# Decays of the second and third chunk made by one activation, in a Mamba block with eight experts on 8 cores

## The chip, the cores and the metric

The kernel runs on all 8 cores of one Trainium2 chip, one batch element per core: each core takes 512 tokens of width 128 and the same weights. The cores don't exchange anything. The metric is the device time of the slowest core, in microseconds. Each core has TensorE (matmuls), VectorE, ScalarE (activations), GpSimd and the queue of SyncE, which issues most DMAs.

## What is computed

All in float32. Per core, with T = 512 tokens, D = 128, 256 inner channels, 16 states and 8 experts:

```python
xn = layernorm(layernorm(x)) * g + b
xi, z = split(xn @ W_in)                      # 128 -> 2 x 256
xc = silu(causal_conv(xi, taps=4) + conv_b)
dt_lo, B, C = split(xc @ W_xp)                # 8, 16, 16
delta = softplus(dt_lo @ W_dt + dt_bias)      # T x 256
A = -exp(A_log)                               # 256 x 16
for t in range(T):                            # the scan, for each channel and state
    h = h * exp(delta[t] * A) + (delta[t] * xc[t]) * B[t]
    y[t] = sum_over_states(h * C[t])
y = (y + xc * D_skip) * silu(z)
x = x + layernorm(y @ W_out + layernorm(x))
# experts: the two best of eight, computed densely with weights 0 for the others
f = layernorm(x)
w = softmax_of_two_best(f @ W_router + b_router)
m = sum over e of w[e] * (relu(f @ W1[e] + b1[e]) @ W2[e] + b2[e])
x = x + layernorm(m)
```

## The kernel before

The 512 tokens are four chunks of 128. For each chunk there are 8 pairs of states; pair i of the kernel is pair i % 8 of chunk i // 8, so i runs from 0 to 31. A pair passes through these steps, each on its own engine:

- `fill_drive(i)` on TensorE spreads B over the partitions into one of three PSUM banks `vb`; it waits until the scan three pairs back has read that bank. `drive(i)` on VectorE multiplies it by delta*xc.
- `decay(j)` on ScalarE makes exp(delta*A) for one state j (two activations of 128x127, one per half of the channels; 128 of them in all) into one of two slots of `decays`. `first_decay` makes the factors with which a chunk's first token takes the carried state.
- `add_carry(i)` and `scan(i)` on VectorE: the recurrence over 4 x 128 positions in one instruction.
- `multiply_c(i)` on GpSimd multiplies by C; for some pairs (`PAIRED`) `add_pair(i)` adds the two states there. `sum_states(i)` on TensorE adds the result into `ypsum` by transposes: 4 of them, or 2 for a paired i. `pring` has three buffers, so `multiply_c(i)` waits for `sum_states(i-3)`.

At the end of a chunk c follow `gate` (VectorE), `turn_y` (TensorE, then ScalarE), `project_out` (TensorE), `residual`, `deviation_out`, `add_input`, `deviation_in`, `experts_input` (VectorE and ScalarE in turn), `turn_f` (TensorE, then ScalarE) and `router`. Only then can the chunk's experts start: per expert two halves of `layer1` (TensorE), two `relu` (ScalarE, two activations each), two halves of `layer2` (TensorE) and one `add_expert` (VectorE). That is 64 halves of `layer1` and 64 of `layer2`, each of two matmuls. `layer1` of the third expert of a chunk needs a bank that the first expert's `relu` has read, and `layer2` of an expert needs `opsum`, which the expert before leaves free with `add_expert`.

The first chunk also needs the rest of the projections: `conv_in`, `gate_in`, `x_dbl` and `time_steps` on TensorE work for the chunks 1 to 3 while chunk 0 is scanned; `silu`, `gate_silu` and `step_size` on ScalarE read them, with a table load ahead of each kind of function. `keep_busy` on TensorE (`keep`, six times) multiplies zeros into a free bank.

The order of the work on each engine is written out by hand as tables: `TENSOR`, `SCALAR`, `VECTOR` and `GPSIMD` give each step its place, and each engine runs its steps by that place, in order, waiting on semaphores. `JOINT` names a chunk whose decays are made together with those of the next chunk by one activation. Its value is 4 here, a chunk that doesn't exist, so all decays are made chunk by chunk. `slot` says in which of the two slots a chunk's decays lie.

```python
def slot(c):
    return (c + JOINT) % 2
```

SyncE's queue issues in this order: C of chunk 0, half of W1, C of chunk 1 (once `split_xdbl` has stored it), the rest of W1, half of W2, C of chunk 2 (once `multiply_c(7)` is done), the rest of W2, C of chunk 3.

## Time and profile before

| | |
|---|---|
| median of 3 runs | 126.08 us (125.53 to 126.13) |
| profiled execution, device time | 126.35 us |
| its span, slowest core (core 6) | 124.5 us |
| spans of the other cores | 122.9 to 123.9 us |
| TensorE busy on core 6 | 110.0 us (88%) |
| ScalarE busy | 97.7 us (78%) |
| VectorE busy | 95.0 us (76%) |
| GpSimd busy | 77.7 us (62%) |

All times below are microseconds from the start of core 6's span, unless a core is named. A busy time that adds up an engine's instructions counts overlaps once; an instruction's own duration can be longer than the distance to the next one's start, since neighbours overlap. A matmul of float32 appears as two records, so "x4" on TensorE is two matmuls. What a timeline row has in brackets is the idle time of the engine ahead of the row and the instruction that ended it.

### The profile page before, as it was taken

How to read it: one execution, taken by the hardware profiler on the slowest of the kernel's cores; microseconds unless marked ns; L12 is line 12 of the kernel's file. 1: busy time of each engine (PE TensorE's matmuls, PEld its weight loads, DVE VectorE, ACT ScalarE, POOL GpSimd, SP SyncE). 2: the span in 40 equal slices, each digit the busy share in tenths (PEclk: the TensorE clock that was granted, in tenths of full speed). 3: DMA queues.
4: the chain of work that ended last, by engine and by line, in shares of the span. 5: the costliest groups of instructions: out<-in, count | busy, mean ns of one | idle time of the engine just before them, and what ended most of it. 6: DMA issues, size and time to landing. Idle time of an engine off the chain costs nothing.

```text
span 124.5 us, 2614 instructions; the slowest of 8 cores (122.9 to 124.5 us)
## 1 busy us (share of the span) xinstructions
PE 110.0 (88%) x792; PEld 99.7 (80%) x792; DVE 95.0 (76%) x245; ACT 97.7 (78%) x335; POOL 77.7 (62%) x129
## 2 busy tenths in 40 slices
PE   5387999799488998989999999999998999999960
PEld 5175846665366897989999999999997999999960
DVE  3557689998967999999999998999998554313451
ACT  2576899995986999999999789979995348749721
POOL 5014939969598589999999899586976001630000
PEclk9999999999655799999999999999999999999999
DMA  3540198700499999803600000000000000000200
GB/s 84 133 149 0 14 173 271 268 1 8 88 268 232 315 228 309 252 7 95 242 0 11 0 0 0 0 5 0 0 0 5 0 0 5 0 5 0 63 0 21
DMA packets 6685, 10.12 MB, mean 81 GB/s; under 512 B 1560, under 2 KB 3216, under 8 KB 6672
## 3 DMA queue, kind: packets, MB, share of 16 engines
q1 hardware_dynamic: 6252, 9.83, 28.6%
q10 hardware_dynamic: 420, 0.14, 0.4%
q8 instruction: 6, 0.10, 0.3%
q14 instruction: 7, 0.06, 0.1%
HBM read 9.67 MB, written 0.29 MB: 80 GB/s over the span
## 4 chain that ended last, share of the span: by engine, by line
PE 69%; DVE 12%; ACT 5%; POOL 4%; issue 3%; DMA 3%; ACTq 1%; DVEq 0%; POOLq 0%
PE opsum L954 19%; PE hpsum L937 17%; PE ypsum L872 8%; DVE hst L1143 5%; PE hpsum L734 3%; PE ypsum L954 3%; PE vb L937 3%; DMA rows<-in_L_attn_ln_b 3%; POOL pring L509 3%; PE vb L849 3%; PE work L789 2%; ACT decays L624 2%; PE work L896 2%; DVE vb L1117 1%; PE work L894 1%
## 5 line engine op out<-in xcount | busy, mean ns | idle before, releaser
L509 POOL TENSOR_TENSOR pring<-hst,cb 128x512 f32<-128x512 f32 x32 | 40.7, 1276 | 6.7 <-DVE hst L1143 6.1
L624 ACT ACTIVATE decays<-delta,Amat 128x127 f32<-128x127 f32 x128 | 39.9, 394 | 0.0
L1143 DVE TENSOR_TENSOR_SCAN hst<-decays,vb 128x512 f32<-128x512 f32 x32 | 38.2, 1210 | 0.9 <-ACT decays L624 0.8
L672 ACT ACTIVATE hb<-hpsum,late_cols 128x128 f32<-128x128 f32 x112 | 32.3, 368 | 4.0 <-PE hpsum L937 3.7
L954 PE MATMUL opsum<-w,hb 128*128 128x128 f32 x224 | 31.4, 277 | 0.5 <-DVE acc L1198 0.5
L937 PE MATMUL hpsum<-xft,w 128*128 128x128 f32 x224 | 30.3, 276 | 0.0
L954 PEld LDWEIGHTS opsum<-w,hb 128*128 128x128 f32 x224 | 28.0, 192 | 1.0 <-DVE acc L1198 0.9
L937 PEld LDWEIGHTS hpsum<-xft,w 128*128 128x128 f32 x224 | 27.7, 192 | 0.0
L1117 DVE TENSOR_TENSOR vb<-du,vb 128x512 f32<-128x512 f32 x32 | 21.1, 681 | 0.2 <-PE vb L849 0.2
L872 PE MATMUL ypsum<-ident,pring 128*128 128x128 f32 x104 | 17.0, 292 | 1.1 <-POOL pring L509 0.6
L872 PEld LDWEIGHTS ypsum<-ident,pring 128*128 128x128 f32 x104 | 13.3, 151 | 2.3 <-POOL pring L509 0.9
L1198 DVE SCALAR_TENSOR_TENSOR acc<-opsum,wr,acc 128x128 f32<-128x128 f32 x28 | 9.7, 348 | 7.0 <-PE opsum L954 4.1
L849 PE MATMUL vb<-xd,pick 128*128 128x256 f32 x32 | 12.5, 412 | 2.7 <-DVE hst L1143 2.2
L849 PEld LDWEIGHTS vb<-xd,pick 128*128 128x128 f32 x32 | 6.5, 214 | 5.0 <-DVE hst L1143 3.4
L516 POOL TENSOR_TENSOR pring<-pring 128x256 f32<-128x256 f32 x12 | 8.8, 730 | 0.7
L470 POOL TENSOR_SCALAR ex<-lg,mx 128x8 f32<-128x8 f32 x4 | 1.3, 316 | 11.2 <-DVE mx L1175 11.2
L762 PE MATMUL hpsum<-xnT,wconv 128*128 128x384 f32 x16 | 7.1, 575 | 0.0
L422 POOL TENSOR_TENSOR wconv<-win,conv_raw 128x128 f32<-128x128 f32 x8 | 4.0, 536 | 3.2 <-DVE xn L1051 3.2
L731 PE MATMUL vb<-ident 128*128 128x64 f32 x18 | 4.6, 430 | 1.5 <-POOL ident L397 1.5
L440 POOL TENSOR_SCALAR dskip<-xc,late_cols 128x128 f32<-128x128 f32 x8 | 4.8, 611 | 1.2 <-ACT xc L579 1.2
L731 PEld LDWEIGHTS vb<-ident 128*128 128x128 f32 x18 | 4.1, 325 | 1.8 <-POOL ident L397 1.5
L672 ACT ACTIVATE hb<-vb,late_cols 128x128 f32<-128x128 f32 x16 | 4.7, 380 | 0.1
(139 smaller groups left out, 151.0 us busy)
## 6 DMA issues: line engine op xcount, KB each, us to landing
cb<-c_dram SPq DMA_DIRECT2D x6, 512.0 KB, 6.5
w<-in_L_ffn_W SPq DMA_DIRECT2D x2, 1024.0 KB, 9.8
cb<-c_dram SPq DMA_DIRECT2D x4, 256.0 KB, 6.3
conv_raw<-in_L_attn_conv_w SPq DMA_DIRECT2D x1, 512.0 KB, 4.3
out_x<-xo SPq DMA_DIRECT2D x4, 64.0 KB, 1.6
xs<-in_L_attn_x SPq DMA_DIRECT2D x1, 192.0 KB, 4.0
win<-in_L_attn_W_in ACTq DMA_DIRECT2D x1, 128.0 KB, 2.9
wz<-in_L_attn_W_in SPq DMA_DIRECT2D x1, 128.0 KB, 4.3
```

Source lines behind the costliest of these rows:

```text
L509: pool.tensor_tensor(pring[:, i % RP, :, :, :], hst[:, 2 * p:2 * p + 2, :, :], cb[:, c % CBUF, 2 * p:2 * p + 2, :].unsqueeze(2).broadcast_ ...
L516: pool.tensor_tensor(pring[:, i % RP, 0, :, :], pring[:, i % RP, 0, :, :], pring[:, i % RP, 1, :, :], ALU.add).then_inc(p_ready, 1)
L624: act.activation(decays[:, slot(c), n, h, 1:P], delta[:, h, c * P + 1:(c + 1) * P], ACT.Exp, scale=Amat[:, h, n:n + 1]).then_inc(exp_done, 1)
L672: last = act.activation(hb[:, i % HID, f, :], hidden_bank(c, e)[:, f * P:(f + 1) * P], ACT.Relu, bias=late_cols[:, B1C + u:B1C + u + 1])
L731: pe.matmul(bank[:, 0:P // 2], ident[:, :], ident[:, 0:P // 2], start=True, stop=True)
L849: pe.matmul(vb_flat[i % VB][:, DI:2 * DI], pick[:, p:p + 1].broadcast_to([XR, P]), xd[:, :, span(c)], start=True, stop=True).then_inc(b_fi ...
L872: last = pe.matmul(ypsum[:, h * P:(h + 1) * P], pring[:, i % RP, s, h, :], ident[:, :], is_transpose=True, start=False, stop=(p == NP - 1 ...
L937: last = pe.matmul(hidden_bank(c, e)[:, f * P:(f + 1) * P], w1[:, e, f * P:(f + 1) * P], xft[:, c, :], start=(f == 0), stop=(f == FC - 1), ...
L954: last = pe.matmul(bank[:, 0:D], hb[:, i % HID, f, :], w2[:, e, f, :], start=(f == 0), stop=(f == FC - 1), skip_group_check=True)
L1117: dve.tensor_tensor(v, du[:, :, span(c)].unsqueeze(1).broadcast_to([P, 2, NH, P]), spread.unsqueeze(2).broadcast_to([P, 2, NH, P]), ALU.mu ...
L1143: dve.tensor_tensor_scan(hst[:, 2 * p:2 * p + 2, :, :].rearrange("p s h t -> p (s h t)"), decays[:, slot(c), 2 * p:2 * p + 2, :, :].rearra ...
L1198: dve.scalar_tensor_tensor(out=acc[:, c, :], in0=expert_bank(c, e)[:, 0:D], scalar=wr[:, c, e:e + 1], in1=acc[:, c, :], op0=ALU.mult, op1= ...
```

## The change

`JOINT` becomes 1: each decay of chunk 1 is one activation of 128x2x127 which writes both slots, the decay of chunk 1 into slot 0 and that of chunk 2 into slot 1. The 64 activations of 128x127 for the chunks 1 and 2 become 32 of 128x2x127. Chunk 0's decays now lie in slot 1, so a joint decay of pair p waits for the scan of pair p of chunk 0. The places for decays 32 to 47 in the table no longer issue anything. All four tables are new. No other code differs; the entries `split_b1`, `later_input`, `diagonals`, `turn_later` and `copy_later`, and those of `keep` from the seventh on, issue nothing in either kernel. All lines after the tables are one line lower in the file.

```diff
-JOINT = 4
+JOINT = 1
...
-    'keep': [32, 33, 34, 36, 37, 38, 39, 40, 41, 47, 48, 49],
+    'keep': [20, 21, 29, 37, 38, 45, 46, 49, 50, 51, 52, 53],
...
-    'decay': [0, 1, 2, 3, 4, 5, 6, 7, 8, 9, 10, 11, 12, 13, 14, 15, 22, 24, 25, 26, 29, 30, 31, 33, 34, 36, 37, 38,
+    'decay': [0, 1, 2, 3, 4, 5, 6, 7, 8, 9, 10, 11, 12, 13, 20, 21, 22, 24, 25, 26, 27, 28, 30, 31, 32, 34, 36, 37,
...
```

The code that the new value of `JOINT` selects is in both kernels (numbers of the kernel before: lines 619 to 622):

```python
both = delta[:, h, c * P:(c + 2) * P].rearrange("p (c t) -> p c t", c=2)
act.activation(decays[:, :, n, h, 1:P], both[:, :, 1:P], ACT.Exp, scale=Amat[:, h, n:n + 1]
               ).then_inc(exp_done, 1)
```

First place: ScalarE in the first chunk. `decays` are the decays, `xc` the result of silu, `gz` the gate, `delta` the step sizes. Before:

```order
L624 ACTIVATE decays<-delta,Amat 128x127 x32
L577 ACT_TABLE_LOAD
L579 ACTIVATE xc<-hpsum,cols 128x384 x2
L584 ACTIVATE gz<-opsum 128x512
L584 ACTIVATE gz<-hpsum 128x512
L587 ACT_TABLE_LOAD
L600 ACTIVATE delta<-hpsum,late_cols 128x384
L600 ACTIVATE delta<-opsum,late_cols 128x384
L603 ACT_TABLE_LOAD
L624 ACTIVATE decays<-delta,Amat 128x127 x2
```

Now:

```order
L625 ACTIVATE decays<-delta,Amat 128x127 x28
L578 ACT_TABLE_LOAD
L580 ACTIVATE xc<-hpsum,cols 128x384 x2
L585 ACTIVATE gz<-opsum 128x512
L585 ACTIVATE gz<-hpsum 128x512
L588 ACT_TABLE_LOAD
L601 ACTIVATE delta<-hpsum,late_cols 128x384
L601 ACTIVATE delta<-opsum,late_cols 128x384
L604 ACT_TABLE_LOAD
L625 ACTIVATE decays<-delta,Amat 128x127 x4
L622 ACTIVATE decays<-delta,Amat 128x2x127 x2
```

Four decays of chunk 0 moved behind the step sizes.

Second place: ScalarE from the first `a_first` of chunk 1 to `xft`, the step behind which the router and the experts of chunk 0 stand. Before:

```order
L631 ACTIVATE a_first<-Amat,delta 128x16 x2
L624 ACTIVATE decays<-delta,Amat 128x127 x6
L631 ACTIVATE a_first<-Amat,delta 128x16 x2
L644 ACTIVATE yg<-work 128x256
L624 ACTIVATE decays<-delta,Amat 128x127 x6
L553 ACTIVATE rsc<-mvc 128x1
L555 ACTIVATE rsc<-rsc 128x1
L624 ACTIVATE decays<-delta,Amat 128x127 x4
L553 ACTIVATE rsc<-mvc 128x1
L555 ACTIVATE work<-rsc 128x1
L624 ACTIVATE decays<-delta,Amat 128x127 x6
L648 ACTIVATE xft<-work 128x128
```

Now (the two rows of `a_first` and its first two joint decays stand just ahead):

```order
L622 ACTIVATE decays<-delta,Amat 128x2x127 x10
L645 ACTIVATE yg<-work 128x256
L622 ACTIVATE decays<-delta,Amat 128x2x127 x6
L632 ACTIVATE a_first<-Amat,delta 128x16 x2
L622 ACTIVATE decays<-delta,Amat 128x2x127 x2
L554 ACTIVATE rsc<-mvc 128x1
L556 ACTIVATE rsc<-rsc 128x1
L622 ACTIVATE decays<-delta,Amat 128x2x127 x4
L554 ACTIVATE rsc<-mvc 128x1
L556 ACTIVATE work<-rsc 128x1
L622 ACTIVATE decays<-delta,Amat 128x2x127 x4
L649 ACTIVATE xft<-work 128x128
```

Before, 24 single decays stood between the last table load and `xft`; now 4 single and 28 joint ones stand there.

Third place: TensorE ahead of the first `layer1` (`hpsum<-xft,w`). `hpsum<-idle,ident` is `keep_busy`, `ypsum<-ident,pring` is `sum_states`, `vb<-xd,pick` is `fill_drive`. Before:

```order
L849 MATMUL vb<-xd,pick 128x256
L734 MATMUL hpsum<-idle,ident 128x256 x3
L849 MATMUL vb<-xd,pick 128x256
L734 MATMUL hpsum<-idle,ident 128x256 x3
L901 MATMUL work<-ident,xf 128x128
L859 MATMUL ypsum<-ident,dskip 128x128 x2
L872 MATMUL ypsum<-ident,pring 128x128 x2
L905 MATMUL work<-wrt,xft 128x8
L849 MATMUL vb<-xd,pick 128x256
L937 MATMUL hpsum<-xft,w 128x128 x4
```

Now:

```order
L860 MATMUL ypsum<-ident,dskip 128x128 x2
L735 MATMUL hpsum<-idle,ident 128x256 x2
L873 MATMUL ypsum<-ident,pring 128x128 x8
L850 MATMUL vb<-xd,pick 128x256 x2
L873 MATMUL ypsum<-ident,pring 128x128 x4
L735 MATMUL hpsum<-idle,ident 128x256
L902 MATMUL work<-ident,xf 128x128
L850 MATMUL vb<-xd,pick 128x256
L906 MATMUL work<-wrt,xft 128x8
L938 MATMUL hpsum<-xft,w 128x128 x12
```

The sums of the pairs 9, 10 and 11 and the fills of the pairs 14 and 15 moved ahead of the first `layer1`, three of the six `keep_busy` went further forward, and the first three experts' `layer1` now stand in one block.

## Rows read from the trace of the kernel before

**Rows 1.** The page: busy times, granted clock in 40 slices, costliest groups.

```profile
PE 110.0 (88%) x792; PEld 99.7 (80%) x792; DVE 95.0 (76%) x245; ACT 97.7 (78%) x335; POOL 77.7 (62%) x129
...
PEclk9999999999655799999999999999999999999999
...
L1143 DVE TENSOR_TENSOR_SCAN hst<-decays,vb 128x512 f32<-128x512 f32 x32 | 38.2, 1210 | 0.9 <-ACT decays L624 0.8
```

**Rows 2.** Stretches of core 6: length, busy PE, PEld, DVE, ACT, POOL, clock, DMA.

```profile
45.00:60.00 15.00, 14.09 (x120) 13.21 (x119) 14.85 (x35) 14.36 (x54) 14.36 (x22) 1.00 0.63 182
60.00:90.00 30.00, 30.00 (x271) 29.97 (x270) 28.61 (x77) 27.93 (x108) 25.64 (x43) 1.00 0.04 16
```

**Rows 3.** Timeline of ScalarE, chunk 0 and after: start, length, what, idle ahead.

```profile
15.45 9.44 ACT L624 ACTIVATE decays<-delta,Amat 128x127 f32<-128x127 f32 x32
...
26.21 1.05 ACT L579 ACTIVATE xc<-hpsum,cols 128x384 f32<-128x384 f32 x2
...
29.36 0.60 ACT L584 ACTIVATE gz<-hpsum 128x512 f32<-128x512 f32 x1 [1.62 <-PE hpsum L778]
...
31.27 0.58 ACT L600 ACTIVATE delta<-hpsum,late_cols 128x384 f32<-128x384 f32 x1
...
33.64 0.69 ACT L624 ACTIVATE decays<-delta,Amat 128x127 f32<-128x127 f32 x2
...
37.78 0.38 ACT L644 ACTIVATE yg<-work 128x256 f32<-128x256 f32 x1 [0.90 <-PE work L886]
...
40.51 0.20 ACT L553 ACTIVATE rsc<-mvc 128x1 f32<-128x1 f32 x1 [0.61 <-DVE mvc L1038]
...
44.10 0.26 ACT L648 ACTIVATE xft<-work 128x128 f32<-128x128 f32 x1
...
46.00 1.11 ACT L672 ACTIVATE hb<-hpsum,late_cols 128x128 f32<-128x128 f32 x4
```

**Rows 4.** Groups of ScalarE by line and shape: busy, mean ns of one, idle ahead.

```profile
L593 ACT ACTIVATE delta<-opsum,late_cols 128x128 f32<-128x128 f32 x2 | 0.6, 363 | 0.5 <-PE opsum L797 0.5
```

**Rows 5.** The chain that ended last, in order of time: start, length, what.

```profile
45.01 0.89 PE hpsum L937 x8
45.90 0.12 PE vb L849
46.02 0.43 PE ypsum L872 x4
...
120.38 0.36 DVE acc L1198
```

**Rows 6.** Timeline of TensorE: start, length, what, idle ahead.

```profile
38.30 0.76 PE L894 MATMUL work<-xh,ident 128*128 128x128 f32 x2 [0.56 <-ACT yg L644]
...
39.93 2.55 PE L734 MATMUL hpsum<-idle,ident 128*128 128x256 f32 x6
...
42.44 1.46 PE L734 MATMUL hpsum<-idle,ident 128*128 128x256 f32 x6
...
49.61 0.38 PE L849 MATMUL vb<-xd,pick 128*128 128x256 f32 x1 [0.51 <-DVE hst L1143]
...
53.30 0.44 PE L872 MATMUL ypsum<-ident,pring 128*128 128x128 f32 x2 [0.41 <-POOL pring L516]
...
96.04 0.71 PE L954 MATMUL opsum<-w,hb 128*128 128x128 f32 x4 [0.49 <-DVE acc L1198]
```

**Rows 7.** Stretches of one microsecond of core 6, columns as in rows 2.

```profile
32.00:33.00 1.00, 0.00 (x0) 0.00 (x0) 0.96 (x2) 0.98 (x2) 0.60 (x1) 0.50 0.27 94
...
42.00:43.00 1.00, 1.00 (x6) 0.86 (x5) 1.00 (x2) 0.97 (x6) 0.00 (x0) 0.93 1.06 311
```

**Rows 8.** Timeline of VectorE, scans and drives.

```profile
16.86 2.36 DVE L1143 TENSOR_TENSOR_SCAN hst<-decays,vb 128x512 f32<-128x512 f32 x2 [0.61 <-ACT decays L624]
19.13 1.27 DVE L1117 TENSOR_TENSOR vb<-du,vb 128x512 f32<-128x512 f32 x2
...
54.17 1.21 DVE L1143 TENSOR_TENSOR_SCAN hst<-decays,vb 128x512 f32<-128x512 f32 x1
```

More of the change, by code:

```diff
@@ L42 @@
-    'turn_y': [29, 83, 136, 189],
-    'project_out': [30, 86, 139, 192],
-    'turn_f': [42, 99, 152, 201],
-    'router': [45, 102, 155, 204],
-    'turn_weights': [64, 120, 170, 217],
-    'output_biases': [68, 123, 173, 220],
[7 rows of a table removed]
+    'fill_drive': [0, 1, 2, 5, 8, 9, 11, 18, 22, 23, 30, 33, 34, 42, 43, 48, 61, 67, 68, 77, 82, 88, 91, 103, 109,
+                   112, 125, 129, 141, 146, 156, 161],
+    'conv_in': [3, 4, 10, 12],
+    'gate_in': [6, 17],
+    'x_dbl': [16],
+    'time_steps': [19],
@@ new lines @@
+    'turn_later': [28],
+    'keep': [20, 21, 29, 37, 38, 45, 46, 49, 50, 51, 52, 53],
+    'skip': [7, 36, 86, 145],
+    'sum_states': [13, 14, 15, 24, 25, 26, 27, 31, 39, 40, 41, 44, 62, 72, 74, 78, 89, 98, 101, 106, 114, 115, 130,
+                   133, 147, 150, 157, 158, 175, 182, 183, 184],
+    'turn_y': [32, 83, 136, 187],
+    'project_out': [35, 90, 139, 190],
+    'turn_f': [47, 104, 155, 199],
+    'router': [54, 110, 159, 202],
+    'turn_weights': [65, 122, 172, 217],
+    'output_biases': [69, 126, 176, 220],
[6 rows of a table added]
@@ L74 @@
-    'deviation_o': [137, 144, 157, 168],
+    'decay': [0, 1, 2, 3, 4, 5, 6, 7, 8, 9, 10, 11, 12, 13, 20, 21, 22, 24, 25, 26, 27, 28, 30, 31, 32, 34, 36, 37,
+              39, 40, 42, 43, 46, 47, 48, 49, 56, 57, 58, 59, 60, 61, 63, 64, 65, 68, 69, 70, 71, 72, 73, 74, 75, 76,
+              77, 83, 84, 87, 88, 100, 101, 107, 114, 127],
+    'silu': [14, 15],
+    'gate_silu': [16, 17],
+    'step_size': [18, 19],
+    'first_decay': [23, 33, 81],
+    'turn_y': [29, 78, 110, 135],
+    'deviation_out': [35, 85, 115, 137],
@@ L85 @@
-    'gate': [30, 64, 99, 135],
-    'residual': [33, 70, 106, 139],
-    'add_input': [36, 73, 109, 141],
-    'experts_input': [39, 75, 112, 142],
-    'top_two': [42, 83, 115, 145],
-    'softmax': [50, 89, 121, 146],
-    'add_expert': [57, 62, 67, 72, 77, 80, 85, 88, 95, 97, 104, 107, 111, 114, 117, 123, 129, 134, 136, 138, 140,
-                   143, 144, 147, 149, 150, 151, 154, 156, 157, 158, 159],
-    'output_stats': [133, 137, 148, 160],
-    'output': [152, 153, 155, 161],
+    'split_xdbl': [19],
@@ L95 @@
+    'gate': [31, 66, 104, 135],
+    'residual': [38, 75, 111, 140],
+    'add_input': [41, 80, 114, 142],
+    'experts_input': [43, 84, 118, 144],
+    'top_two': [47, 88, 122, 145],
+    'softmax': [54, 96, 127, 147],
+    'add_expert': [59, 63, 70, 73, 78, 81, 89, 97, 100, 105, 109, 112, 115, 120, 124, 128, 133, 134, 137, 141, 143,
+                   146, 148, 149, 150, 151, 152, 156, 157, 158, 159, 161],
+    'output_stats': [138, 139, 155, 162],
+    'output': [153, 154, 160, 163],
 }
 GPSIMD = {
-    'diagonals': [4, 10, 13, 14, 22, 23, 24, 25, 26, 31, 32, 81, 85, 88, 91, 92],
```

77 lines of the change are left out of this document (31 added, 46 removed), and 13 rows, old and new, of the table TENSOR.

## The prediction, made before the changed kernel was run

> **What bounds the kernel now.** I read the busy times first [rows 1]: TensorE is busy 88% of the span, ScalarE and VectorE 78% and 76%. Such shares are averages, so the stretches come next [rows 2]. From 45 to 60 TensorE is idle 0.9 us, from 60 to 90 not at all. The chain of waits gives the ends of this dense part: the first `layer1` starts at 45.01, the last matmul has ended when `add_expert` starts at 120.38 [rows 5]. So the time is three terms: when `layer1` starts, the matmul work that is left then, and what TensorE loses by waiting behind that point; its last wait before was at 96.04 [rows 6]. A faster ScalarE counts only where it moves one of the three. Its own timeline [rows 3] comes last: it shows what stands ahead of `xft` at 44.10, behind which the router and the experts of chunk 0 wait.
>
> **The price of a joint decay.** Thirty-two single ones in a row take 9.44 us, so 0.295 us from start to start [rows 3]. For the columns, compare two activations of `delta` with the same operands: 128x384 takes 0.58 us [rows 3], 128x128 0.363 us [rows 4], so 0.22 us for 256 columns, and 127 more columns are 0.109 us. A joint decay takes 0.404 us and replaces two of 0.295: 0.186 us saved, 32 times, 6.0 us of ScalarE. Bounds: no cost for the columns (0.295) and nothing saved (0.59). I take 0.404, since both parts of it come from measured rows.
>
> **First term: when `layer1` starts.** Four single decays of chunk 0 leave the place ahead of silu: 4 x 0.295 = 1.18 us. Silu, at 26.21 before, comes at 25.03. That holds only if `conv_in` is ready. TensorE's last part of it now stands behind `fill_drive(6)`, which needs scan 3. VectorE makes three drives, then three scans from 16.86, where it waited 0.61 us for decays anyway [rows 8], then two drives and scan 3, which ends at 22.7 (two scans end 2.3 us behind their start and two drives 1.2, so 1.14 and 0.59 each; rows 8). The rest of `conv_in` and its fill are 1.6 us behind that: 24.3. So ScalarE's earlier silu carries through: `x_dbl`, the gate that waited 1.62 us for TensorE, the step sizes and the table loads all move by 1.18, and the decays that began at 33.64 begin at 32.46 [rows 3].
>
> From there to `xft` ScalarE took 10.46 us: 24 single decays are 7.08, waits 0.90 and 0.61 [rows 3], the other activations (`a_first`, `yg`, four small ones) the remaining 1.87. Now the stretch holds 4 single decays (1.18), 28 joint ones (28 x 0.404 = 11.31) and the same 1.87: 14.36 us. The two waits are covered, because `gate`, `project_out` and `residual` come some 0.5 to 1 us ahead of the place at which ScalarE reaches them. So `xft` is at 46.82. The half of the saving that belongs to chunk 2 comes too early here: ScalarE pays for it before it is needed. `layer1` followed `xft` after 0.91 us, one `fill_drive` of 0.12 and its pipeline included [rows 3, 5]; the fill now stands ahead of the router, so 0.7 us, and **`layer1` starts at 47.5, 2.5 us later**. If a joint decay cost 0.295, it would be 28 x 0.109 = 3.1 us earlier and VectorE's order would bind, near 46; at 0.59 it would start at 52.7.
>
> **Second term: the work left.** Ahead of `layer1` there now also stand the sums of the pairs 9, 10 and 11 (10 is paired: 4 + 2 + 4 transposes, 0.43 us for two of them in the chain's row of x4, so 1.1 us) and two fills of 0.12 [rows 5]: 1.34 us less is left. The other matmuls are the same ones. To know what the stretch from 45.01 to 120.38 held, I add the work at the full rate: 128 halves of 0.447 us (0.89 us for two, rows 5) are 57.2; sums 7.7, fills 2.2, and skips, projections, turns, routers and biases some 6.0, by the same rates: 73.1 of 75.4 us. **Before, TensorE lost 2.3 us; now 71.8 us of work is left.**
>
> **Third term: what is lost by waiting.** The idle times that the timeline shows are 0.51, 0.41 and 0.49 [rows 6], 1.4 in all; the rest of the 2.3 us is the pipeline that fills again behind each (two transposes take 0.44 instead of 0.22 at 53.30), about 0.25 per wait. In the changed order I find three waits. ScalarE goes on after `xft` with four joint decays (1.62), a small one, and two `relu` (four activations, 1.11 us, rows 3): ends at 49.8, and `layer1` of the third expert needs them. TensorE has four halves until then, to 49.3: 0.5 + 0.25 lost. `layer2` of the third expert needs `add_expert` of the second, which VectorE has behind scans 16 and 17: about 0.35 + 0.25. `turn_y` of chunk 1 comes 0.15 before the gate. Sum 1.5 us. Where the wait at 96.04 was (0.49 + 0.25), VectorE has one `add_expert` fewer ahead of scan 31, while TensorE reaches `turn_y` of chunk 3 with two halves fewer done; I give this place 0 to 0.7 and take 0.3. Total 1.8 us against 2.3.
>
> VectorE is as full as TensorE until 90 [rows 2], so it could take over. By the changed order scan 16 starts at about 54.1, as before (54.17, rows 8), so it neither gains nor loses. Here lies why so much freed ScalarE time buys so little: behind 50 nothing waits long for ScalarE. Its decays ended only 0.8 us of VectorE's idle time in the whole span [rows 1].
>
> Other moves cost nothing that I can find. C of chunk 1 is stored 1.18 us earlier. C of chunk 2 and the second half of W2 queue behind `multiply_c(7)`, which comes some 2 us later, and are used only behind 57; the cover is that slack of several microseconds.
>
> **The sum.** 47.5 + 71.8 + 1.8 = 121.1 against 120.4: +0.7 us. The tail behind the last matmul is the same. The profiled execution took 126.35 with this span of 124.5, 1.85 us around it; the median of the three runs is 126.08, 0.27 lower, and the +0.7 goes on the median: **126.8 us**. What a measurement of this kernel can tell from no change is about 0.5%, 0.63 us, so the forecast lies just on that bound.
>
> **Rival one: the clock is at its lower level when `layer1` starts.** The granted clock was 0.50, which is 1.2 GHz, in the stretch 32 to 33 in which TensorE was idle, and came back to 2.4 GHz in 42 to 43 [rows 7], after TensorE had worked without a break from 38.30 [rows 6]. At the lower clock the three `keep_busy` took 2.55 us, at the full one 1.46 [rows 6]. In the new order TensorE has gaps of 1 to 2 us between 32 and 36.5 and again between 44 and 47.5, and only one `keep_busy` near the end. If the clock is low at 47.5 and comes back as late as it did there (42.1 against 38.3), 3.8 us go at half rate: 1.9 us lost, of which the 0.75 at the first relu is covered. 126.8 + 1.15 = 128.0. Against it: after the first gaps the matmuls at half rate fill 39 to 43 again, which would bring the clock back as before. It decides from the point at which the gaps behind 44 are enough to lower it.
>
> The Trainium skill, page "TensorE: Matmul & The Clock Gate", section "HAM oscillation — how this bites in real kernels", speaks against this change: idle stretches between bursts of matmuls make the chip lower the array's clock, so that every next burst starts cold. The trace agrees for the stretch at 32 [rows 7]. By that rule the burst at 47.5 starts cold and the sum is this rival's; by the rows alone it need not.
>
> **Rival two, the other side: nothing is lost behind `layer1`.** With ScalarE free of 32 activations behind 50, every `relu` comes as soon as its matmul ends, and the waits of the third term vanish: 47.5 + 71.8 = 119.3, that is 1.1 us less than before, 125.0 us. For it: 128 relu activations follow 32 decays instead of 66. Against it: two of the three waits before were for VectorE's scans and sums, not for ScalarE [rows 6]. A joint decay of less than 0.404 us would help the same way. With half of these waits gone it is 126.1.
>
> **Rival three: the joint form saves nothing** (0.59 us each, by a cost per row of its two-row pattern). `layer1` at 52.7: about +5 us, 131. No row shows such a form; nothing in the rows of longer activations hints at it.
>
> **How the numbers follow.** Forecast (+0.4 to +1.1): 0.46, split evenly by the bound of 0.63 us. Clock: 0.20, slower. Rival two, from -1.1 to +0.3: 0.30, of which 0.16 is faster by over 0.5% and 0.14 within. Rival three: 0.04. So faster 0.16, same 0.37, slower 0.47. The range goes from halfway into rival two, 125.4, to the clock's case with half a microsecond of further waits, 128.5; outside are some 0.1 below and 0.1 above.
>
> **What the changed profile would show.** Joint decays at 0.40 us from start to start, about 0.50 each by their own length. Silu at 25.0, the decays behind the step sizes at 32.5, `xft` on ScalarE at 46.8, the first `layer1` at 47.5. Busy time of ScalarE down by 6 us, to 91.7. The wait of the second block of `layer1` for `relu`, 0.5 us. A granted clock of 1.00 from 44 on; if rival one holds, 0.5 in 46 to 51 and matmuls there at twice the time. I am wrong if `layer1` starts before 46.5 or after 48.5, or if TensorE has over 1 us of new idle time between 60 and 120.

## The result and the profile after

| | before | changed |
|---|---|---|
| median | 125.88 us (125.53 to 126.13, 4 runs) | 128.22 us (128.10 to 128.56, 4 runs) |
| profiled execution, its slowest span (core 6 in both) | 126.35, 124.5 us | 128.56, 126.7 us |
| other cores | 122.9 to 123.9 us | 123.5 to 126.2 us |
| first `layer1` by the timeline, all cores | 43.3 to 44.9 | 46.6 to 48.6 |

The changed kernel is slower: ratio 1.0187 (1.0154 to 1.0220). The forecast was 126.8, with 125.4 to 128.5 as its range. The direction and the range held; the size was 1.4 us too small. In some executions one die, sometimes both, ran at a lower clock whatever the kernel and took several per cent longer: ratios and core medians leave these out (five of the six of `b_keep_w1`, five of the twelve of `a_keep_w1c`), and so do the medians with a star, while the other medians are over all executions.

The page of the changed kernel, its first lines and one group; line numbers are one higher than before:

```profile
PE 111.0 (88%) x792; PEld 101.0 (80%) x792; DVE 94.1 (74%) x245; ACT 92.7 (73%) x303; POOL 77.3 (61%) x129
...
PEclk9999999999589975699999999999999999999999
...
L622 ACT ACTIVATE decays<-delta,Amat 128x254 f32<-128x254 f32 x32 | 13.4, 493 | 0.0
```

ScalarE lost 5.0 us of busy time, TensorE gained 1.0, although it does the same matmuls [rows 1]. The clock's line shows why, a lower clock, and where: before it had one dip, at a quarter of the span; now it has two, and the second one (7, 5, 6, at 44 to 54 us) lies where the experts of chunk 0 begin.

ScalarE's timeline answers to rows 3:

```profile
15.19 8.27 ACT L625 ACTIVATE decays<-delta,Amat 128x127 f32<-128x127 f32 x28
...
24.77 1.05 ACT L580 ACTIVATE xc<-hpsum,cols 128x384 f32<-128x384 f32 x2
...
27.93 0.60 ACT L585 ACTIVATE gz<-hpsum 128x512 f32<-128x512 f32 x1 [1.61 <-PE hpsum L779]
...
32.20 1.27 ACT L625 ACTIVATE decays<-delta,Amat 128x127 f32<-128x127 f32 x4
...
34.58 4.07 ACT L622 ACTIVATE decays<-delta,Amat 128x254 f32<-128x254 f32 x10
39.03 0.38 ACT L645 ACTIVATE yg<-work 128x256 f32<-128x256 f32 x1 [0.38 <-PE work L887]
...
47.78 0.28 ACT L649 ACTIVATE xft<-work 128x128 f32<-128x128 f32 x1 [0.96 <-PE work L902]
```

The first decay starts 0.26 us earlier than before in this execution (15.19 against 15.45), so each forecast place is read 0.26 lower. Silu: 24.77 forecast, 24.77 measured. Decays behind the step sizes: 32.20 and 32.20. Ten joint decays take 4.07 us, the last one's own length 0.49 included: 3.58 / 9 = 0.398 us from start to start, 0.404 forecast. The forecast leaves the measured path only at `yg` (0.38 us of wait) and at `xft`, which waits 0.96 us for TensorE's turn: 47.78 instead of 46.56.

Why TensorE is late there stands in its own timeline, core 6 first (`ypsum<-ident,pring` are the sums of the states, `hpsum<-idle,ident` is `keep_busy`):

```profile
41.59 0.82 PE L873 MATMUL ypsum<-ident,pring 128*128 128x128 f32 x6
44.44 0.44 PE L873 MATMUL ypsum<-ident,pring 128*128 128x128 f32 x2 [2.03 <-POOL pring L517]
...
45.67 1.00 PE L873 MATMUL ypsum<-ident,pring 128*128 128x128 f32 x4 [0.56 <-POOL pring L510]
46.46 1.06 PE L735 MATMUL hpsum<-idle,ident 128*128 128x256 f32 x2
...
48.55 4.88 PE L938 MATMUL hpsum<-xft,w 128*128 128x128 f32 x24
```

And core 4 of the same execution:

```profile
41.93 1.28 PE L873 MATMUL ypsum<-ident,pring 128*128 128x128 f32 x6
43.44 0.44 PE L873 MATMUL ypsum<-ident,pring 128*128 128x128 f32 x2 [0.23 <-POOL pring L517]
...
46.62 2.03 PE L938 MATMUL hpsum<-xft,w 128*128 128x128 f32 x16
49.07 1.16 PE L938 MATMUL hpsum<-xft,w 128*128 128x128 f32 x8 [0.42 <-ACT hb L673]
...
53.29 0.71 PE L955 MATMUL opsum<-w,hb 128*128 128x128 f32 x4 [0.36 <-DVE acc L1199]
```

The stretches of the two cores, columns as in rows 2. Core 6:

```profile
40.00:44.00 4.00, 2.41 (x19) 2.02 (x17) 3.92 (x11) 3.97 (x13) 3.92 (x5) 1.00 1.02 290
44.00:46.00 2.00, 1.00 (x6) 0.80 (x7) 1.96 (x6) 1.97 (x8) 2.00 (x4) 0.96 0.72 167
46.00:48.00 2.00, 1.95 (x8) 1.37 (x6) 1.05 (x3) 1.04 (x5) 1.75 (x2) 0.50 1.01 384
```

Core 4:

```profile
40.00:44.00 4.00, 3.77 (x17) 2.97 (x15) 3.85 (x13) 3.97 (x13) 3.92 (x5) 0.64 1.01 223
44.00:46.00 2.00, 1.43 (x9) 1.02 (x8) 2.00 (x4) 1.97 (x7) 1.98 (x3) 1.00 0.88 127
```

Core 6 was at the full clock from 36 to 44. Its sums ran fast, so it then stood idle for 2.03 us until GpSimd had pair 10, and for another 0.56 for pair 11; shortly before 46 the clock fell to 1.2 GHz, and the sum of pair 11, the `keep_busy`, the turn, the router and all 24 records of the first three experts' `layer1` ran at half rate. Core 4 was at the lower level for most of 40 to 43. There the same six transposes took 1.28 us instead of 0.82 and the `keep_busy` ahead of them took longer too, so TensorE had almost no gap (0.23 us) and was back at 2.4 GHz at 44. The core that was slow there came out ahead: layer1 at 46.62 and a span of 123.5 us against 48.55 and 126.7.

GpSimd also delivered pair 10 a microsecond earlier on core 4 (43.44 against 44.44). That this alone didn't close the gap is seen on two cores that got the pair at nearly the same time: core 2, at the full clock, at 43.81 after 1.92 us of idle time, and core 5, at the lower level in 40 to 42:

```profile
43.66 0.44 PE L873 MATMUL ypsum<-ident,pring 128*128 128x128 f32 x2 [0.20 <-POOL pring L517]
```

The slowest cores had a second stretch at the lower clock, earlier. Core 6, at 0.57 in 32 to 36 (core 0, with 1.00 there, takes 1.47 us for twelve such transposes):

```profile
32.11 3.60 PE L873 MATMUL ypsum<-ident,pring 128*128 128x128 f32 x16
...
36.30 0.70 DVE L1118 TENSOR_TENSOR vb<-du,vb 128x512 f32<-128x512 f32 x1 [1.00 <-PE vb L850]
36.91 1.21 DVE L1144 TENSOR_TENSOR_SCAN hst<-decays,vb 128x512 f32<-128x512 f32 x1
...
38.26 1.27 POOL L510 TENSOR_TENSOR pring<-hst,cb 128x512 f32<-128x512 f32 x1 [0.84 <-issue]
```

The fill of pair 8 stands behind these sums and a `keep_busy`, so its drive waits 1.00 us, its scan ends at 38.12, and GpSimd, idle for 0.84 us, multiplies pair 8 at 38.26. From there to the transposes of pair 10 it is 6.2 us on core 6, core 4 and core 0 alike: the lower clock of 32 to 36 makes the pairs 10 and 11, and with them the turn, late.

The view of cores, clock and span (mean clock of the whole span), shows three of the cores:

```profile
core 2: 123.8 us, clock 0.992
...
core 4: 123.5 us, clock 0.978
...
core 6: 126.7 us, clock 0.960
```

The cores 2, 4 and 5 start `layer1` at the full clock and end at 123.5 to 123.8 us. The cores 0 and 7 start it at half and end at 125.0. The cores 1, 3 and 6 start it at half too, had the lower clock in 32 to 35 as well, and end at 126.0 to 126.7. Counted from an equal start of the first decay (it differs by 0.6 us between cores), the three groups end at 123.5, 125.0 and 126.0 to 126.2: the cold `layer1` is worth 1.5 us of a core's span, the earlier stretch 0.9 to 1.2 more. The cores exchange nothing, so the slowest of eight sets the time, and a fall that some cores escape still costs in full.

The chain of waits of core 6, answering to rows 5:

```profile
46.67 0.85 PE hpsum L735 x2
...
48.70 4.73 PE hpsum L938 x24
...
122.57 0.36 DVE acc L1199
```

The end of the dense part moved from 120.38 to 122.57, 2.19 us, which is the growth of the span (2.2).

### The profile page after: what moved, and what is told of

Same layout as the page of the kernel before. It is cut to its first block, busy times and chain, and to the rows that moved or that the text cites. A ratio compares the mean times of both kernels' runs of the same rounds, so it can differ in the third digit from the quotient of the medians.

```text
span 126.7 us, 2583 instructions; the slowest of 8 cores (123.5 to 126.7 us)
## 1 busy us (share of the span) xinstructions
PE 111.0 (88%) x792; PEld 101.0 (80%) x792; DVE 94.1 (74%) x245; ACT 92.7 (73%) x303; POOL 77.3 (61%) x129
## 4 chain that ended last, share of the span: by engine, by line
PE 76%; DVE 8%; POOL 5%; issue 4%; DMA 2%; ACT 2%; DVEq 0%; POOLq 0%; ACTq 0%
PE hpsum L938 21%; PE opsum L955 20%; PE ypsum L873 10%; PE hpsum L763 4%; POOL pring L510 4%; PE vb L850 3%; PE ypsum L955 3%; PE vb L938 3%; DMA xs<-in_L_attn_x 2%; PE work L790 2%; DVE hst L1144 2%; PE work L897 1%; DVE conv L1067 1%; PE hpsum L735 1%; PE hpsum L750 1%
## 5 line engine op out<-in xcount | busy, mean ns | idle before, releaser
L938 PE MATMUL hpsum<-xft,w 128*128 128x128 f32 x224 | 31.8, 288 | 0.0
L938 PEld LDWEIGHTS hpsum<-xft,w 128*128 128x128 f32 x224 | 29.3, 204 | 0.0
L625 ACT ACTIVATE decays<-delta,Amat 128x127 f32<-128x127 f32 x64 | 19.7, 404 | 0.0
L850 PE MATMUL vb<-xd,pick 128*128 128x256 f32 x32 | 11.6, 391 | 2.2 <-DVE hst L1144 2.2
L622 ACT ACTIVATE decays<-delta,Amat 128x254 f32<-128x254 f32 x32 | 13.4, 493 | 0.0
L763 PEld LDWEIGHTS hpsum<-xnT,wconv 128*128 128x128 f32 x16 | 3.8, 253 | 2.3 <-issue 1.8
## 6 DMA issues: line engine op xcount, KB each, us to landing
win<-in_L_attn_W_in ACTq DMA_DIRECT2D x1, 128.0 KB, 3.3
wz<-in_L_attn_W_in SPq DMA_DIRECT2D x1, 128.0 KB, 5.7
```

The lines of the kernel that those rows point to most:

```text
L622: act.activation(decays[:, :, n, h, 1:P], both[:, :, 1:P], ACT.Exp, scale=Amat[:, h, n:n + 1]).then_inc(exp_done, 1)
L625: act.activation(decays[:, slot(c), n, h, 1:P], delta[:, h, c * P + 1:(c + 1) * P], ACT.Exp, scale=Amat[:, h, n:n + 1]).then_inc(exp_done, 1)
L763: last = pe.matmul(hpsum[h][:, 0:REST], wconv[:, k, h * P:(h + 1) * P], xnT[:, k + P:k + T], start=(k == 0), stop=(k == TAPS - 1))
L850: pe.matmul(vb_flat[i % VB][:, DI:2 * DI], pick[:, p:p + 1].broadcast_to([XR, P]), xd[:, :, span(c)], start=True, stop=True).then_inc(b_fi ...
L938: last = pe.matmul(hidden_bank(c, e)[:, f * P:(f + 1) * P], w1[:, e, f * P:(f + 1) * P], xft[:, c, :], start=(f == 0), stop=(f == FC - 1), ...
```

## The experiments

Theory A: the lower clock at the first `layer1` makes most of the loss. Theory B: the later start itself (28 joint decays ahead of `xft`) makes it. Theory C came up on the way: C of chunk 1 lands late on single cores. Beside each median stands that of the kernel before on the same chip. "Core median" is the median span over all eight cores of a kernel's executions: it tells what a typical core does, while the time is that of the slowest one. For the kernel before it is 123.3 us over 85 executions, for the changed one 124.5.

### Is it the clock?

`b_keep0` is the kernel before without `keep_busy`:

```diff
-KEEP = 6
+KEEP = 0
```

> The kernel before without its six keep_busy. Theory clock: the clock that fell at 32 has not come back when layer1 starts at 45, some 3.8 us of it run at half rate, and the time rises by 1 to 2 us to 127 to 128. Theory late start: the keep_busy are only load, xft comes no later without them, and the time stays within 0.4 us of 126.0.

127.89 us against 126.2, ratio 1.0134 (1.0089 to 1.0180). `layer1` starts at 43.2 to 44.4, as before, but at half clock on all cores, and some of them stay there until 48 to 50. Core 5, TensorE's timeline and a stretch:

```profile
44.16 1.91 PE L937 MATMUL hpsum<-xft,w 128*128 128x128 f32 x8
```

```profile
44.00:46.00 2.00, 2.00 (x10) 2.00 (x11) 1.26 (x7) 1.05 (x4) 1.72 (x5) 0.50 1.06 256
```

Eight records take 1.91 us instead of 1.05. So a cold `layer1`, with no change of order, is worth 1.7 us.

`a_keep_gaps` is the changed kernel with eleven `keep_busy`, five of them put into the gaps ahead of the pairs 10 and 11:

```diff
-KEEP = 6
+KEEP = 11
...
-    'keep': [20, 21, 29, 37, 38, 45, 46, 49, 50, 51, 52, 53],
+    'keep': [20, 21, 29, 37, 38, 41, 41, 41, 41, 44, 45],
```

> The changed kernel with five more keep_busy (matmuls of zeros) in TensorE's two gaps ahead of the first layer1: four ahead of the sum of pair 10 (gap of 2.03 us), one ahead of the sum of pair 11 (0.56 us). Nothing else moves. Theory clock (the loss is the lower clock in which the first layer1 start): the clock stays at 1.00 through 44 to 52 on core 6, xft comes at about 46.7 instead of 47.78, layer1 starts at 47.4 instead of 48.70 and its first 24 records take 3.2 us with the wait for relu instead of 4.73; the time falls by 2 to 2.5 us to about 126. Theory late start (the loss is that ScalarE makes chunk 2's decays ahead of xft): layer1 still starts at 47.4 or later, the time falls by 0.5 us at most, to about 127.8.

127.32 us against 126.2, ratio 1.0063 (1.0025 to 1.0100), core median 123.85. The clock is 1.00 from 44 on on all eight cores of the profiled execution, and seven of them have spans of 123.1 to 124.0. Core 6 has 125.4, for another reason (theory C, below). The time of theory A, about 126, was missed.

`a_keep_moved` has the same number of `keep_busy` as the changed kernel, six, at other places:

```diff
-    'keep': [20, 21, 29, 37, 38, 45, 46, 49, 50, 51, 52, 53],
+    'keep': [20, 21, 41, 41, 41, 44, 46, 49, 50, 51, 52, 53],
```

> The changed kernel with its own six keep_busy at other places and none added: two behind the step sizes as in it, three in the gap ahead of the sum of pair 10, one ahead of the sum of pair 11 (before they were ahead of fill 10, behind the skip term and ahead of turn_f). Theory clock: what counts is that the gap is filled; the clock is at 1.00 when layer1 starts on most cores, 126.8 to 127.6. Theory load (only more matmuls help): the clock still falls ahead of layer1 and the time stays at 128.2.

127.53 us against 126.17*, ratio 1.0114 (1.0070 to 1.0158), core median 123.4. Seven cores end at 123.1 to 124.0, all at the full clock when `layer1` starts; core 6, whose C came 1.8 us late, at 125.6. So it isn't the number of fillers but their place. Both kernels take back 0.9 to 1.6 us of the 2.3, and on a typical core 0.65 to 1.1; the interval of `a_keep_gaps` lies clear of the changed kernel's, that of `a_keep_moved` just touches it.

### What do the joint form and the later start cost?

`b_joint` has the order of before and only the joint form:

```diff
-JOINT = 4
+JOINT = 1
```

> The kernel before with JOINT = 1 alone, its own orders kept: the 32 decays of chunk 1 become joint ones at their places, those of chunk 2 go away. 24 joint ones stand ahead of xft, 0.109 us dearer each: xft 1.1 to 2.6 us later (1.5 us of waits ahead of it can cover a part), layer1 at 46.3 to 47.6. Theory late start: the time rises by as much as the start, 1.2 to 2.5 us, whatever the clock shows. Theory clock: 0.8 to 1.5 us if the clock is at 1.00 when layer1 starts, and 2 us or more only on cores that show 0.5 there.

127.27 us against 126.2, ratio 1.0088 (1.0057 to 1.0119), core median 124.8. ScalarE on core 6:

```profile
42.72 2.48 ACT L621 ACTIVATE decays<-delta,Amat 128x254 f32<-128x254 f32 x6
45.10 0.25 ACT L648 ACTIVATE xft<-work 128x128 f32<-128x128 f32 x1
```

Here (2.48 - 0.49) / 5 = 0.398 us again, now in another order. `xft` comes at 44.07 to 45.10 against 42.54 to 44.10, the clock is 1.00 at `layer1` on all cores, and still the time grows by 1.1 us: theory B has a part of its own.

`b_keep_more` gives the kernel before the same eleven `keep_busy`, in its own gaps, to have a partner for `a_keep_gaps`:

```diff
-KEEP = 6
+KEEP = 11
...
-    'keep': [32, 33, 34, 36, 37, 38, 39, 40, 41, 47, 48, 49],
+    'keep': [21, 21, 23, 23, 23, 32, 33, 34, 36, 37, 38],
```

> The kernel before with five more keep_busy in the gaps of TensorE between 30.9 and 33.3 (two behind the step sizes' matmuls, three behind the fill of pair 9); the six others stay. Theory clock: the clock doesn't fall at 32 on any core; the sums of the pairs 5 to 7, that took 2.6 us at half rate, take 1.3, so gate, yg and xft come about 1 us earlier on the slow cores, and the time falls by 0.5 to 1.2 us to about 125.0. Theory late start: also faster, but only by what xft moves. If nothing is gained, ScalarE's decays bind xft even without its two waits of 0.90 and 0.61 us.

126.52 us against 126.2, ratio 1.0027 (1.0006 to 1.0048): no gain, where about 125.0 was expected, although the dip of the clock at 32 to 42 is gone on six cores of the profiled execution and begins only at 37 on two, and the core median fell to 122.7. So the kernel before, too, lost about 0.6 us on a typical core to its clock. Typical cores of the two orders, each with eleven fillers, differ by 123.85 - 122.7 = 1.15 us. This isn't yet the price of the later start alone: here the five new fillers stand in the gaps ahead of 33, in `a_keep_gaps` only in those behind 41, and its cores 1 and 5 are at 0.50 in 32 to 34.

### Why the slowest core doesn't follow

In both kernels with eleven fillers one or two cores stay behind. The chain of core 6 in `a_keep_gaps`:

```profile
27.29 1.52 DMA c_dram<-xdc
...
29.21 10.06 DMA cb<-c_dram
...
39.34 1.27 POOL pring L510
```

The load of C for chunk 1 takes 10.06 us there, and GpSimd stands for 2.3 us. `b_keep_more` shows the same on core 1 (9.46 us; 2.3 of wait) and core 7 (1.8), `a_keep_moved` on core 6 (1.8). In the kernel before the waits for it were 0 to 1.1 us. In the changed kernel no core's GpSimd waited for C: each began chunk 1 0.14 us behind the scan of pair 8, which it needs as well. The weights W1 and W2 are issued right behind that load. Four kernels make SyncE's queue wait for it first:

```diff
             load_c(1)
+            sp.wait_ge(c_loaded[1], 32)
             load_w1(1)
```

> The kernel before with the five more keep_busy and with SyncE's queue waiting until C of chunk 1 has landed before it issues the next half of W1 (one line more). Theory: on the cores of 124.2 to 124.8 us the kernel with the keep_busy alone lost 1 to 2 us because C of chunk 1 shared the DMA engines with W1 and W2 and landed late (GpSimd waited 1.8 and 2.3 us for it in the profile). With the queue's wait no core waits for C, every core ends at 121.8 to 122.8 and the time is 124.0 to 124.8. Rival: the late C comes from the other cores' traffic, not from this core's own queue; then the time stays at 126.3 to 126.7. A third: W2 is then late and TensorE waits for it at its first layer2, which costs 1 us or more.

> The changed kernel with the five more keep_busy and the queue's wait for C. With the clock and the late C both taken away, what is left is the changed order itself. Theory clock and C: the time is 125.3 to 126.0 (the undisturbed cores of the run with the keep_busy alone ended at 123.1 to 124.0), no worse than the kernel before. Theory late start: its undisturbed cores are still 1.5 us or more behind those of the kernel before given the same two aids, because layer1 starts at 46.2 to 47 there and at 42.2 to 43 here.

> The kernel before with the queue's wait alone. In its profile GpSimd waited at most 1.1 us for C, on cores that were not the slowest, since the lower clock held the others up more. Expected: 0 to 0.4 us less than before, 125.7 to 126.2; with more gain the late C was a part of the time before as well.

> The changed kernel with the queue's wait alone. Theory clock: the first layer1 still meet the lower clock on several cores, the time falls by 0.8 us at most (what GpSimd waited for C on the cores 1, 3 and 6), to 127.4 to 128.2. Theory late C (the transfer is the main cause and the clock falls only because TensorE idles for it): the clock stays up on most cores and the time falls to 126.5 or less.

| kernel | median, before | ratio | core median |
|---|---|---|---|
| `b_keep_more_c` | 129.14, 126.08 | 1.0202 (1.0121 to 1.0282) | 122.8 |
| `a_keep_gaps_c` | 126.71, 126.08 | 1.0051 (1.0024 to 1.0077) | 123.8 |
| `b_c` | 126.24, 126.08 | 1.0019 (0.9997 to 1.0042) | 123.55 |
| `a_c` | 128.07, 126.08 | 1.0160 (1.0135 to 1.0185) | 125.0 |

`a_c`, without more fillers, still starts `layer1` cold on five cores, although C has landed on all of them by 35.8 and GpSimd needs it only at 36.8 or later: the late C isn't what lowers the clock there. The two kernels with more fillers missed the times that theory C gave them. In `a_keep_gaps_c` the slowest core of the profile, core 2 with 125.3 us, had C by 35.40; it was at the lower clock in 32 to 37, and GpSimd began chunk 1 at 38.44, behind a late scan. In `b_keep_more_c` the typical core is as fast as in `b_keep_more`, but W2 now comes late. TensorE's waits on its core 3:

```profile
PE opsum L955 <- DMA w<-in_L_ffn_W: 1.9, 1, 1.9
```

The clock falls again there, and the slowest span of its executions is 127.2 in the median.

Four kernels issue both weights early, once C of chunk 0 is there and ahead of the store of chunk 1's C:

```diff
+            sp.wait_ge(c_first[3], 16)
+            load_w1(1)
+            load_w2(0)
             store_c(1)
             load_c(1)
-            load_w1(1)
-            load_w2(0)
```

> The kernel before with the five more keep_busy, and with the second half of W1 and the first half of W2 issued early, as soon as C of chunk 0 has landed (about 20), ahead of the store and load of C of chunk 1. They then move while the DMA engines are idle (24 to 30 in the profile of before), so C of chunk 1 has the engines nearly to itself and W2 isn't late either. Theory: no core waits for C or W2, all cores end at 121.8 to 122.8, the time is 124.0 to 124.8, below both kernels. Rival: the rest of the spread comes from transfers of other cores and the time stays above 125.5.

> The changed kernel with its five more keep_busy and the same early weights. Clock and transfers no longer disturb it, so this is the price of the changed decays and orders by themselves. Its undisturbed cores ended at 123.1 to 124.0 so far: time 125.3 to 126.0. Against the kernel before with the same aids (124.0 to 124.8) that is 1 to 1.5 us of the order itself; if the two come out equal, the order costs nothing and the clock was all.

> The kernel before with the early weights alone. The lower clock still holds the slow cores up at 33 to 42: 125.5 to 126.1, at most 0.6 us less than before. Theory that the transfers are a main cost of the kernel before too: 125.2 or less.

> The kernel before with JOINT = 1, its orders kept, with the five more keep_busy and the early weights: the joint decays alone, without clock or transfers. In the run with JOINT alone xft came at 44.1 to 45.1 (before: 42.5 to 44.1) and layer1 to the last matmul took 74.3 (75.4 before). Expected: 0.5 to 1.2 us above the kernel before with the same aids, so 124.8 to 125.8.

127.77 to 128.46 us against 125.94, ratios of 1.0159 to 1.0171, whatever the order and the fillers; all four missed what was expected. The chain of core 1 of `b_keep_w` shows why:

```profile
28.57 5.59 DMA c_dram<-xdc
...
34.58 9.17 DMA cb<-c_dram
...
43.81 1.26 POOL pring L510
```

The small store that took 1.5 us takes 5.59 behind the two loads of weights (3.2 to 6.1 us on the other cores and kernels of this group whose chains show it), and the load of C follows it: GpSimd starts chunk 1 at 43.81.

Last, only W1 goes ahead, at its own wait, and W2 stays behind chunk 1's C:

```diff
+            sp.wait_ge(c_first[3], 16)
+            load_w1(1)
             store_c(1)
             load_c(1)
-            load_w1(1)
+            sp.wait_ge(c_loaded[1], 32)
             load_w2(0)
```

The wait on `c_loaded` is only in the two kernels whose names end in `c`.

> The kernel before with the five more keep_busy and only the second half of W1 issued early, once C of chunk 0 has landed; half of W2 stays behind C of chunk 1. With W1 and W2 both early the store of C, 24 KB, took 5.6 us instead of 1.5 behind them. Now 2 MB instead of 3 move ahead of it and should be through by 25 to 26, and C of chunk 1 shares the engines with 1 MB instead of 2. Theory: GpSimd waits for C at most 0.5 us, W2 is in time, cores end at 121.8 to 123, the time is 124.0 to 125.2. Rival: the transfers of all eight cores together are the limit, some core is always late, and the time is 126 or more.

> The changed kernel with its five more keep_busy and the same early half of W1. If no core is disturbed by clock or transfers, this is the price of the changed order itself: 125.3 to 126.0, 1 to 1.5 us above the kernel before with the same aids if the late start counts, equal to it if the clock was all.

> The kernel before with eleven fillers and W1 of layer 1 early, W2 of layer 0 right behind chunk 1's C without a wait. Theory: its time is 125.1 to 125.8 us, at or under the kernel before, with GpSimd waiting up to 1.5 us for C on one or two cores; rival (the late C is worth more than the clock gives back): 126.3 to 127.

> The kernel before with eleven fillers in TensorE's gaps, the weights W1 of layer 1 issued early (after the first states), and W2 of layer 0 issued only once chunk 1's C has landed. If the late transfer of C on single cores is what holds the slowest core (theory), GpSimd waits at most 0.5 us for chunk 1's C on every core, all cores stand at full clock from 32 us on, and the time is 124.5 to 125.3 us, 0.6 to 1.2% under the kernel before. If the wait only moves W2 (rival), TensorE waits for W2's last piece by 1 us or more on some core and the time is 126 to 129.

> The changed kernel with the same fillers' number in its own gaps and the same orders of the weights. Theory: layer 1 starts at 46.2 to 47.2 at full clock on every core, and the time is 126.0 to 126.5 us, about 1.2 us over the same aids in the kernel before: the price of the later start alone. Rival (the changed order gives the start back behind it once nothing is late): within 0.4 us of the other kernel of this call, 124.8 to 125.5.

| kernel | median, before | ratio | core median |
|---|---|---|---|
| `b_keep_w1` | its one execution: 125.28 | | 122.6 |
| `a_keep_w1` | 127.24, 126.17* | 1.0091 (1.0053 to 1.0129) | 124.05 |
| `b_keep_w1_again` | 125.79, 125.99 | 1.0006 (0.9983 to 1.0030) | 122.8 |
| `b_keep_w1c` | 125.38, 125.99 | 0.9944 (0.9918 to 0.9971) | 122.45 |
| `a_keep_w1c` | 127.19*, 125.99 | 1.0070 (1.0036 to 1.0105) | 123.85 |

`b_keep_w1c` lies below the kernel before by its ratio, though less than expected: GpSimd still waits 0.9 and 1.1 us for C on the cores 1 and 7. The page of its slowest core, 7, shows a full clock throughout, and the chain of that core what is late:

```profile
30.53 8.23 DMA cb<-c_dram
...
38.85 10.91 DMA w<-in_L_ffn_W
```

The load of C still takes 8.23 us on this core, though W2 isn't under way yet and the core's own DMA engines were busy for a share of only 0.14 in 30 to 32 and 0.10 in 36 to 38 (0.73 to 0.75 between). W2's 10.91 us end just at TensorE's need (0.27 us of wait). All spans lie between 122.0 and 123.5.

The changed order with eleven fillers and these orders of the weights is at 1.0070: 1.0070 / 0.9944 = 1.0127, or 1.6 us, on the slowest core, and 1.4 us on a typical one. `a_keep_w1c` expected 126.0 to 126.5 and missed that. Its cores 1 and 6 have spans of 125.4 and 125.7. Core 1, where SyncE issues W2 only once C has landed:

```profile
35.23 0.80 SPq L355 DMA_DIRECT2D w<-in_L_ffn_W  x1
```

```profile
36.55 0.70 DVE L1120 TENSOR_TENSOR vb<-du,vb 128x512 f32<-128x512 f32 x1 [1.72 <-PE vb L852]
37.16 1.22 DVE L1146 TENSOR_TENSOR_SCAN hst<-decays,vb 128x512 f32<-128x512 f32 x1
...
38.51 1.27 POOL L512 TENSOR_TENSOR pring<-hst,cb 128x512 f32<-128x512 f32 x1 [1.56 <-issue]
```

C was there at 35.23, so the 1.56 us that GpSimd loses aren't for C. TensorE was at 0.50 from 32 to 37 on this core and on core 6, filled pair 8 late, and its scan ended at 38.38, 1.6 us later than on core 3. This is the clock again, in a stretch to which no run of the changed order added fillers. It shows in the times too: in the three of the seven undisturbed executions in which no core's mean clock is at 0.96, the time is 125.83, 126.24 and 126.37 us; in the four others it is 127.19 to 127.63. (`a_keep_gaps_c` divides the same way: 126.18 to 126.52, and 126.91 to 127.31 with a core at 0.96 or 0.97.) In the profiled executions of the changed order with more fillers, the six cores with a mean clock of 0.959 (`a_keep_w1c` 1 and 6, `a_keep_gaps_c` 2, `a_keep_w1` 6 and 7, `a_keep_w` 3) all had the clock at 0.50 in 32 to 36. By this division the later start has some 0.5 to 1.0 of the 1.6 us between the two orders (125.83 to 126.37 against 125.38), and the rest is clock.

An undisturbed core of it, TensorE of core 3 (lines two higher):

```profile
43.23 0.44 PE L875 MATMUL ypsum<-ident,pring 128*128 128x128 f32 x2 [0.26 <-POOL pring L519]
...
48.78 1.16 PE L940 MATMUL hpsum<-xft,w 128*128 128x128 f32 x8 [0.42 <-ACT hb L675]
```

The fillers close the gap of 2 us ahead of pair 10 to 0.26. `layer1` starts at 46.33 on this core and ends it at 123.2 us. The cores of `b_keep_w1c` start it at 42.4 to 43.4, and those of them that had the full clock and no wait for C, and whose first decay starts within 0.1 us of this core's, end at 122.0 to 122.6. About 4 us of later start thus end as 0.6 to 1.2 us. From the first `layer1` to the last group of matmuls, core 4 of `b_keep_w1c` needs 74.4 us (42.38 to 116.74) and this core 71.6 (46.33 to 117.96): 2.7 us come back, of which 1.34 are the sums and fills that are already done and the rest waits that are gone.

## Why the forecast was too small

**The price of a joint decay** held: 0.398 us from start to start (0.404 forecast), 0.493 us long (0.50). The bounds of 0.295 and 0.59 are out, and with them rival three.

**First term.** Silu and the decays behind the step sizes came on the hundredth. `xft` forecast for 46.56 (moved by 0.26) came at 46.07 to 46.42 on the three cores with a full clock (their first decays start at 14.66 to 14.94, so the forecast for them is 46.03 to 46.31), and at 47.78 on core 6. A step that failed is the sentence "The two waits are covered, because `gate`, `project_out` and `residual` come some 0.5 to 1 us ahead". On the cores 2, 4 and 5 ScalarE waits neither at `yg` nor at `xft`, so there it is true. At half clock it isn't, because `turn_f` on TensorE stands behind the sum of pair 11 and a `keep_busy`: 0.73 and 0.74 us on the cores 0 and 7, which had the full clock until 43; 0.96 to 1.08 on the cores 1, 3 and 6, where the lower clock of 32 to 35 had also made GpSimd late. The wait of 0.38 us at `yg` on core 6 belongs to that stretch too. The router at half rate adds another 0.22 (0.92 us from `xft` to `layer1` instead of 0.7). So the first term was 1.46 us short on core 6 (48.70 against 47.24) and right within 0.15 us where the clock was full.

**Second and third term.** I forecast 71.8 + 1.8 = 73.6 us behind the start and 73.87 came out, but that is two errors that cancel. Core 4 shows the third term at the full clock: its last `add_expert` starts at 119.34, and its chain's `layer1` some 0.15 behind the record at 46.62, so 72.6 us; less 71.8, 0.8 us are lost. The wait for the first `relu` (0.42, forecast 0.5) and for `add_expert` (0.36, forecast 0.35) are there; those for the gate of chunk 1 and at 96 don't exist. The third term was 1.0 us too large, over half of the way to rival two. (The second term's 1.1 us for the moved sums is right, but not its reading: the row of x4 with 0.43 us is four transposes, not two. A transpose or a fill is one record, where a matmul of `layer1` is two.) Core 6 took 4.64 us until the fill behind its 24 records (48.55 to 53.19) where core 4 took 3.37 (46.62 to 49.99), the wait for `relu` included: 1.27 us for the clock, where rival one had put 1.15.

**The step that made the error** is the choice between the forecast and rival one, at the sentence "Against it: after the first gaps the matmuls at half rate fill 39 to 43 again, which would bring the clock back as before". It took for granted that the clock is low at 39. Where it was (cores 4 and 5), this is what happened and the clock was full at `layer1`. On core 6 it was full from 36 to 44, so nothing filled the stretch, and the three sums moved ahead met GpSimd, which wasn't there yet: a wait of 2.03 us before 44.44. The list of waits in the third term began only behind `layer1`; rival one did speak of gaps of 1 to 2 us, but put them at 44 to 47.5. And no term of the sum held what the first gaps cost: the lower clock of 32 to 35, worth 0.9 to 1.2 us on the cores 1, 3 and 6.

Rival one had 0.20; every one of the four runs lay between 128.1 and 128.6, where it had put 128.0. Its size is right by luck: the cold `layer1` cost 1.5 us of a span and not 1.15, the earlier stretch another 0.9 to 1.2 on the slowest cores, while the waits were 1.0 us fewer.

The Trainium skill, page "TensorE: Matmul & The Clock Gate", section "HAM oscillation — how this bites in real kernels", describes bursts that start cold behind idle stretches, though its own are longer waits, for transfers. The trace agrees on five cores of eight and not on the other three. Rival one should have had more weight, all the more since the slowest of eight cores counts: if each core has some chance of being cold, the time of the whole is cold nearly always.

**"Other moves cost nothing that I can find"** held for the load of C for chunk 1 in the changed kernel: it was issued 1.4 us earlier on core 6 (29.18 against 30.62) and GpSimd didn't wait for it. It missed what shows once the gaps are filled: in single cores of `a_keep_gaps` and `a_keep_moved` that load lands up to 2.3 us late and sets the time.

**The parts of the 2.3 us**, as the runs have them: with the gaps behind 41 filled 0.9 to 1.6 us go away, which is the part of the clock at `layer1`. What is left, 0.8 to 1.4 us over the kernel before, is the later start, the lower clock of 32 to 37 on some cores and, in single executions, the late C. The later start alone is 0.5 to 1.2 us where both orders have the full clock; it isn't shown to a tenth, because no run of the changed order has all its cores there. Against the kernel before as it stands a typical core shows 0.1 to 0.55 us, because that one pays for its own dip at 32 to 42.

**What stays open.** Core 2 and core 0 of the changed kernel have the same gaps, yet one kept the clock. TensorE on core 2:

```profile
43.81 0.44 PE L873 MATMUL ypsum<-ident,pring 128*128 128x128 f32 x2 [1.92 <-POOL pring L517]
...
45.53 0.60 PE L735 MATMUL hpsum<-idle,ident 128*128 128x256 f32 x2
```

On core 0:

```profile
42.99 0.44 PE L873 MATMUL ypsum<-ident,pring 128*128 128x128 f32 x2 [1.91 <-POOL pring L517]
...
45.13 1.06 PE L735 MATMUL hpsum<-idle,ident 128*128 128x256 f32 x2
```

So the rows say that such a gap can lower the clock, not that it must. Whether fillers in the gaps ahead of 32 would bring the changed order to the 123.1 to 124.0 us of its cores at the full clock wasn't tried. Nor is it shown whose transfers make C late on one core and not on its neighbour: the other cores load the same weights at that time, but no run took these away.

## What to carry to other kernels

When work is moved ahead of a stage that bounds the time, list the waits of the bounding engine ahead of that stage too, at the rate that its clock would have there, and put fillers where the engine will wait for another, not where it waited in the old order. On several cores give a fall of the clock that any core may meet the chance of the worst core. And before taking a gain on the typical core for one of the program, look at the spans core by core: the next late thing (here a transfer of C, then of W2, or the lower clock in an earlier stretch) decides. A wait that the trace gives to no releaser is worth a look at every input of the instruction: here GpSimd waited for a scan, not for the load. And a small transfer on the path should neither stand behind large ones nor share its time with them.
